# The last groups of q, the x tiles and the first denominators at the hand-over from convolution to attention

### Which function is being tuned?

```python
def relu_linear_att(qkv):
    ...
    vk = jnp.einsum('bgdn,bgen->bgde', v, k)
    out = jnp.einsum('bgde,bgen->bgdn', vk, q)
    out = out[:, :, :DIM] / (out[:, :, DIM:] + EPS)
    ...
qkv = conv2d(x, w_qkv)
agg = conv2d(qkv, w_dw, padding=SCALE // 2, groups=3 * TOTAL)
agg = conv2d(agg, w_pw, groups=3 * HEADS)
qkv_ms = jnp.concatenate([qkv, agg], axis=1)
out = relu_linear_att(qkv_ms)
out = conv2d(out, w_proj)
...
x = x + _L0_conv_ref(_ln_c(x), ...)
t = _to_tokens(x)
t = t + _L0_ffn_ref(_ln_t(t), ...)
```

### What does the change do?

The last two pairs (four groups) of the last q chunk are copied from `qe` straight into the rows of `qr[3]`, one transfer to a group, without DRAM. The transfers of the first x tile of the next image and of this one stand after the third pair of the last chunk instead of after the last. `den(0)` comes before `fold(1)`, which leaves the convolution, and before `out()`, in which ScalarE adds the bias to the first x tile; its products are issued for the first three row groups first and wait for the fourth after that. The first variance is issued after `attend(1)` instead of before it.

```diff
--- before.py
+++ after.py
@@ -111,8 +111,6 @@
         if t + 1 == NCHUNK:
             ph["fold"](0)
         ph["conv"](t, 0)
-        if t + 1 == NCHUNK:
-            ph["fold"](1)
         if t + 1 < NCHUNK and t + 1 != FIRST_Q:
             ph["qkv"](t + 1)
         ph["conv"](t, 1)
@@ -128,14 +126,17 @@
                 ph["prep"](t + 1)
             else:
                 ph["tr"](t + 1)
+    ph["den"](0)
+    ph["fold"](1)
     ph["out"]()
-    ph["den"](0)
     ph["recip"](0)
     for s in range(NT + 3):
         if s % 2 == 0 and s + 2 < NT:
             ph["den"](s // 2 + 1)
         if s < NT:
             ph["attend"](s)
+        if more and s == 1:
+            ph["var"](0)
         if more and 1 <= s <= NT:
             ph["inverse"](s - 1)
         if more and s < NT:
@@ -148,7 +149,7 @@
             ph["square"](s)
         if 1 <= s <= NT:
             ph["proj"](s - 1)
-        if more and s < NT:
+        if more and 1 <= s < NT:
             ph["var"](s)
         if more and s > NT:
             for w in ((0, 1), (2, 3, 4, 5))[s - NT - 1]:
@@ -491,18 +492,23 @@
                             q_away(t_ - 1, p)
                     if t_ + 1 < NCHUNK:
                         load_dwt(t_ + 1)
-                for p in range(NPAIR):
+                for p in range(NPAIR - 2):
                     q_away(NCHUNK - 1, p)
                     if p == 0:
                         q_back(0, 0, NPAIR - 1)
+                    if p == 2:
+                        if more:
+                            load_x(b, 0)
+                        load_x2(0)
                     if p == 4:
                         q_back(1, 0, 3)
-                    if p == 6:
-                        q_back(1, 4, 5)
-                q_back(1, 6, 7)
-                if more:
-                    load_x(b, 0)
-                load_x2(0)
+                q_back(1, 4, 5)
+                for p in (6, 7):
+                    hold(sp, v_out[p % 2], b * 24 + 25)
+                    for i in range(2):
+                        g = 2 * p + i
+                        sp.dma_start(qr[3][8 * g:8 * g + 8, :].rearrange("p (s n) -> p s n", s=POS), qe[:, 2 * (p % 2) + i, :])\
+                            .then_inc((q_in[1], qe_out[p % 2])[i], 16)
                 for s in range(NT + 1):
                     if more and s + 1 < NT:
                         load_x(b, s + 1)
@@ -771,10 +777,13 @@
                         pe.wait_ge(den_out, b * (NT // 2) + r - 1)
                     else:
                         pe.wait_ge(v_out[r], b * 24 + 25)
-                    for par in range(2):
-                        for c in range(4):
+                    there, late_ = ((0, 1, 2), (3,)) if r == 0 else ((0, 1, 2, 3), ())
+                    for par, c in [(i, c) for cs in (there, late_) for i in range(2) for c in cs]:
                             if r == 0 and par == 0 and c >= 2:
-                                pe.wait_ge(q_in[c - 2], (b * (1, 3)[c - 2] + (1, 3)[c - 2]) * 16)
+                                pe.wait_ge(q_in[c - 2], (b * (1, 4)[c - 2] + (1, 4)[c - 2]) * 16)
+                                if c == 3:
+                                    for i in range(2):
+                                        pe.wait_ge(qe_out[i], b * 128 + 144)
                             last = mm(Vb[r % 2][32 * c:32 * c + 32, :], dn[:, c, 16 - 16 * par:48 - 16 * par],
                                       tile_of(c, 2 * r + par), start=par == 0, stop=par == 1)
                     last.then_inc(den_full, 1)
```

### What did one profiled run look like?

One profiled execution on the slowest core, in us unless ns is written; L12 is line 12 of the kernel. 1 busy time (PEld: TensorE's weight loads), 2 busy tenths in 40 slices (PEclk: granted clock), 3 DMA queues, 4 the chain that ended last, 5 costly groups with the idle time before them and its releaser, 6 DMA issues. The chain is left out here.

```text
span 6151.2 us, 99062 instructions
## 1 busy us (share of the span) xinstructions
PE 5412.0 (88%) x33380; PEld 4492.1 (73%) x33380; DVE 3536.8 (57%) x5687; ACT 2853.0 (46%) x4642; POOL 2421.7 (39%) x1947
## 2 busy tenths in 40 slices
PE   6978898898998989889899798887999999999975
PEld 4766676776676777667667677766888888888864
DVE  4546556555655755655565565555666666666642
ACT  2333343433433434343344343435667666666742
POOL 2332432432333243243243323413655555556540
PEclk8999999999999999999899999998999999999986
DMA  5863324324323333332332432323444444444329
GB/s 162 244 188 102 122 92 129 119 77 140 130 96 127 104 108 114 121 113 95 125 126 82 134 109 87 129 86 134 156 148 150 159 156 151 152 157 134 114 90 399
DMA packets 481569, 824.33 MB, mean 134 GB/s; under 512 B 53181, under 2 KB 342022, under 8 KB 479104
## 3 DMA queue, kind: packets, MB, share of 16 engines
q1 hardware_dynamic: 424064, 698.98, 34.9%
q0 software_dynamic: 39680, 86.67, 4.3%
q10 hardware_dynamic: 17408, 33.56, 1.4%
HBM read 510.92 MB, written 331.11 MB: 137 GB/s over the span
## 5 line engine op out<-in xcount | busy, mean ns | idle before, releaser
L566 POOL TENSOR_TENSOR toep<-dwt,pwt 128x512 f32<-128x512 f32 x512 | 681.6, 1338 | 954.8 <-PE V L721 925.6
L1425 PE MATMUL H<-rowt,w 128*128 128x512 f32 x3408 | 842.1, 404 | 66.5 <-ACT hid L1494 58.1
L1425 PEld LDWEIGHTS H<-rowt,w 128*128 128x128 f32 x3408 | 647.2, 193 | 238.6 <-ACT hid L1494 79.1
L1437 PE MATMUL Y<-w,hid 128*128 128x256 f32 x6816 | 820.0, 280 | 0.0
L1437 PEld LDWEIGHTS Y<-w,hid 128*128 128x128 f32 x6816 | 807.5, 188 | 0.1
L721 PE MATMUL V<-conv_hi_a,toep_hi_a 128*128 128x256 f32 x2048 | 625.3, 305 | 130.6 <-issue 77.7
L666 PE MATMUL G<-xn,wq 128*128 128x512 f32 x1536 | 677.8, 598 | 13.2 <-ACT xn L908 11.8
L721 PE MATMUL V<-conv_in,toep_hi_a 128*128 128x256 f32 x2048 | 598.8, 292 | 0.0
L666 PEld LDWEIGHTS G<-xn,wq 128*128 128x128 f32 x1536 | 288.5, 191 | 356.4 <-issue 338.9
L721 PEld LDWEIGHTS V<-conv_hi_a,toep_hi_a 128*128 128x128 f32 x2048 | 399.2, 195 | 162.4 <-issue 154.1
L1384 POOL TENSOR_TENSOR res<-res,val 128x1024 f32<-128x1024 f32 x71 | 301.9, 4252 | 383.0 <-DVE val L1530 381.5
(11 more groups left out here) (206 smaller groups left out, 11627.9 us busy)
## 6 DMA issues: line engine op xcount, KB each, us to landing
spill<-grid SPq DMA_DIRECT2D x192, 578.0 KB, 2.8
conv_in<-spill SPq DMA_DIRECT2D x384, 289.0 KB, 4.8
w1s<-in_w SPq DMA_DIRECT2D x71, 1024.0 KB
w2s<-in_w SPq DMA_DIRECT2D x71, 1024.0 KB, 5.9
xt<-in_x SPq DMA_DIRECT2D x128, 512.0 KB, 3.8
slots<-q SPq DMA_DIRECT2D x81, 536.0 KB, 10.4
rows<-slots SPq DMA_DIRECT2D x71, 536.0 KB, 3.6
q_rows<-qe SPq DMA_DIRECT2D x128, 256.0 KB, 2.3
```

The source lines that it names most:

```text
L566: nc.gpsimd.tensor_tensor(matrices(n // 2)[0][:, n % 2, :, :].rearrange("p q (c s) -> p q c s", c=8), dwt[:, t_ % 2, g, :].rearrange("p (q ...
L1425: last = mm(Hb[f % 4][:, :], w1[par][hw][:, k, 128 * f:128 * f + 128], rowt[par][hx][:, k, :], start=k + hw + hx == 0, stop=k + hw == 2)
L1437: last = mm(Yb[i][:, 256 * (j % 2):256 * (j % 2) + 256], hid[par][hh][:, f, 128 * j:128 * j + 128], w2[par][hw][:, f, :], start=f + hh + h ...
```

### How fast was the old version?

| what | value |
|---|---|
| median of 3 runs | 6154.21 us |
| the profiled execution, its own time | 6153.06 us |
| its span in the trace | 6151.2 us |
| mean granted TensorE clock | 0.947 |
| TensorE busy | 5412.0 us (88%) |
| VectorE busy | 3536.8 us (57%) |
| ScalarE busy | 2853.0 us (46%) |
| GpSimd busy | 2421.7 us (39%) |

### What was predicted before the run?

Attention's start waits for the first denominators, a path taken to have no slack; 4 + 1.4 + 2 - 1, about 6.4 us per image, 51 us over eight images, gave 6105 us, range 6078 to 6132.

### What happened to the run time?

The edit hardly moved the run time (+0.25%).

The changed kernel takes 6161.02 us (median of 20 runs) where the kernel before takes 6144.05 us (20 runs): a ratio of 1.0025, 95% interval 1.0016 to 1.0035. It is slower by some 15 us by that ratio (the two medians are 17.0 us apart); 51 us of gain had been forecast. The profiled execution after spans 6159.2 us.

The account below looks back on a forecast made before the run.

Parts of the forecast that it names:

- 4 us saved in each image: At the hand-over from last convolution chunk to attention: last pair copied straight to its rows in 4.5 to 5.5 us, not 9.2.
- 1.4 us because the denominators are emptied at once: After den(0): with x loaded early and den(0) ahead of out(), ScalarE empties the denominators at once, 1.4 us saved per image.
- starting the products with the rows at hand gains little: In den(0): starting with the three groups at hand gains little, since the fourth group's products run one behind the other.
- 2 us saved by the fold: Fold leaves the convolution, where it takes TensorE 2.25 us, and runs during the reciprocals with den(1) following: about 2 us saved.
- The x tiles fit: Loads of x tiles, 1 MB, while q is on its way: expected to fit, DMA engines being only 16% busy.
- The variance: First variance moves from a stretch VectorE bounds to after attend(1), where TensorE is waited for: 0.5 to 1 us lost.

### Why was the prediction wrong?

**The main cause: the direct copies are slower than the detour through DRAM.** The prediction put 4.5 to 5.5 us for the copy of the last pair instead of a 9.2 us round trip, an estimate without a row of such a copy, and booked 4 us saved in each image. Measured, the last rows come 10.7 us after the last eviction instead of 9.3, and 11.8 us after the convolution's end instead of 10.2; by way of DRAM, with all else of the change kept, they come 8.9 us after it. With the two pairs sent through DRAM again and all else of the change kept, the kernel took 0.9974 of the time before (interval 0.9962 to 0.9987) where the whole change took 1.0025: the copies cost about 0.5%, some 30 us, twice what the change lost in all; the rows account for 2.9 us per image of it, 23 us. Alone in the kernel before, with the x tiles loaded right behind them, they cost 0.57% (0.44 to 0.70).

**Why they are slow.** A copy of one group goes from 128 partitions into 8 rows. While four of them ran, the DMA engines were busy for 0.56 of the time, at 72 GB/s. Cut into 16 rows each, with the same bytes and packets (values then stand in other places, so that kernel computes something else), they kept the engines busy for 1.02 and the kernel took 0.9983. So about half of the engines worked with 8 rows. The Trainium skill ("DMA: Bandwidth & Descriptors", section "Why a DMA increments its semaphore by 16 and not by 1") says that a transfer uses as many engines, up to 16, as divide the slowest dimension of both its sides: 8 here. The two shares agree with that. The number of engines is only a part of it. From share and rate, a kilobyte held an engine for about 0.12 us in the copies into 8 rows and 0.15 in those into 16, against 0.04 while q's first half returned from DRAM into 128 rows (0.87 at 345 GB/s). So even with all engines the direct copies only drew level with the two legs, 8.5 against 8.9 us to the rows. Why a kilobyte takes that long is not shown here. Nor was the order in the queue tried: the copies of pair 6 stand behind the return of pairs 4 and 5 and were issued at 974.41, 2.1 us after its eviction ended, which may be a part of the 10.7 us. The prediction took the leg saved for the time saved; it should have asked for the rate of the leg that was left.

**The term "1.4 us because the denominators are emptied at once" was right.** From the rows to the emptying it was 5.0 us before and 3.6 after, because ScalarE was no longer at the bias when the products ended. So was the remark that starting the products with the rows at hand gains little: the last product ended 3.59 us after the rows, and 3.62 before the change. The fourth group's products ran one behind the other for these 3.59 us, at a granted clock of 0.50, which is the lower level of 1.2 GHz, after TensorE had been idle for 9.66 us.

**The term "2 us saved by the fold" was mis-sized, and what was left of it was lost.** The prediction counted the 2.25 us that the fold (eight products of 128x264) takes TensorE in the last chunk of the convolution, but TensorE is not all that limits that chunk: it also waits for VectorE's splits, the low halves of the matrices. With the fold moved and the x tiles loaded late, those waits grew by 9.9 us over the run (49.6 to 59.5), 1.2 us per image. The chunk went from 30.4 us to 29.9 where the granted clock was the same (a mean of 0.94 to 0.95): 0.5 us earned of 2. The mean over all images, 30.3 to 29.4, has two images in it that ran the chunk at a clock of 1.00 throughout. With the x tiles early, as in the change, the chunk took 30.6 us, 30.4 in the mean.

**"The x tiles fit" was right of the DMA queue and missed GpSimd.** The prediction expected the first x tiles, loaded while q is still on its way, to fit, from a share of 0.16 of the DMA engines. That share was read at 953 to 957 us; in the two stretches behind it (957 to 961 and 961 to 965.5 us) the kernel before had 1.02 and 0.75. The tiles did not hold q up all the same; loading them late again made the rows later (11.8 to 15.1 us with the direct copies, 8.8 to 10.0 us without). But GpSimd then adds their halves beside a split on VectorE, which takes 1.75 us instead of 0.76, and TensorE waits 0.7 us longer for the split behind it. That is where the rest of the fold's gain went. The Trainium skill ("SBUF — State Buffer", section "SBUF: two separate sides") says that VectorE, in an operation with two SBUF inputs, and GpSimd lock each other out of a port pair they share. The trace comes near that: GpSimd's addition ended at 966.34, and the split, 0.76 us by itself, ended 0.61 us later, at 966.95.

**The variance was mis-sized.** For moving the first variance of the layer norm behind attend(1) the prediction booked a loss of 0.5 to 1 us per image. It was 2.4 us: from attend(0) to the third reciprocal 34.7 us with the variance moved and 32.3 with it in its old place, all else equal (the times, 0.9974 and 0.9958, point the same way, but their intervals overlap). Where it stood, it ran in time that TensorE could not use; moved, it delays the next mean and the projection. The whole change shows only 0.8 us of it in this stretch, because with the variance in its old place the rest of the new order made the stretch 1.5 us shorter (33.8 to 32.3); what of that order did so was not taken apart.

**The sum.** Per image, against the kernel before: rows +1.6, emptying -1.4, last chunk +0.1, emptying to attend(0) +0.1, attend(0) to third reciprocal +0.8: about 1.2 us lost. Added up over the eight images these stretches grew by 9 us, against 15 us measured (10 to 22 by the interval of the ratio). The rest of an image varies by more than what is missing (421 to 425 us within the trace of the kernel before), and no run here resolves it. With the pairs sent through DRAM and the variance in its old place the kernel took 0.9958 of the time before, 26 us less: half of the 51 us that were forecast was in the other parts of the change.

### What carries over to other kernels?

Before a detour through DRAM is cut out, ask of the direct copy what it does per row and per engine, not only how many legs it has: a copy into 8 rows was slower here than two legs that use all engines. An operation that waits is not a loss where its engine has nothing else to do; moving it behind work that others wait for cost more than its length here (2.4 us for 1.08 us of products). And what an earlier load lets start early (here GpSimd beside VectorE) belongs in the sum, as does what limits the place that a removed operation leaves (here VectorE's splits and not TensorE).

### What did the runs show of the hardware that was not expected?

- Copies from SBUF into few rows of SBUF were slow even with all DMA engines busy: 112 GB/s at a share of 1.02 into 16 rows, where a return from DRAM into 128 rows, with some sends to DRAM beside it, moved 345 GB/s at 0.87 in the kernel before.
- Such copies and a load from DRAM slowed each other: with x tiles behind them, both together moved 109 GB/s at a share of 1.02, and the rows came 3 us later than with the x tiles out of the way. A 2 KB packet of an x tile took 0.28 us there and 0.08 in the changed kernel, where no copy ran beside it (medians).
- A VectorE subtraction of 128x578 took 1.75 us instead of 0.76 beside a 1.30 us addition on GpSimd: 0.99 us was added, three quarters of the other operation's length.
